# A transformer layer on one core: the last mixing step, one block's join and a group of GpSimd products placed elsewhere in the feed-forward tail

## The chip, the cores and the metric

The kernel runs on one core of a Trainium2 chip. The metric is the device time of one execution in microseconds (us). The kernel before took 1215.41 us, the median of three runs (1213.79 to 1216.22). Times inside the execution are us from the start of the profiled span. The engines are TensorE (PE; its weight loads PEld), VectorE (DVE), ScalarE (ACT), GpSimd (POOL) and SyncE (SP).

## What is computed

Cut to what matters here (x is 4 x 1024 x 128):

```python
x  = x + attention_block(layernorm(x))
x  = x + W2 @ gelu(W1 @ layernorm(x))        # both weights rounded to -1, 0, 1
# attention_block(x): res = x; xn = LN(x)
score = softmax(q k)                         # 4 batches x 16 heads, 1024 x 1024
out   = score @ v                            # per head 8 candidates (R) of 8 numbers
comp  = softmax over the 8 candidates of (out . Ws + a term of the query)
out   = (comp * out).sum(candidates)         # "mixing"
x2    = res + Wf out + bf
x3    = x2 + Wr2 relu(Wr1 LN(x2))            # the result of the block
```

## The kernel before

Attention works on 64 units, a unit being one head of one batch, in 16 groups of four (`SLOTS`). A unit has eight tiles `t` of 128 keys. In each tile TensorE computes the scores by columns (L1137), ScalarE their exponentials (L1262), TensorE the values (L1147), and the row maxima of a later unit are prepared by TensorE and VectorE (L1118, L1312). GpSimd adds pairs of exponential tiles (L1421) and starts the DMAs that fold them (L1426). They are the denominators, which TensorE sums in `den_bank` (L984). All four heads of a group are then mixed during the next group (`Mixing`, lines 297 to 405): logit product on GpSimd (L390), sums, denominators, query part, maxima and shift on VectorE (L335 to L359), exponentials on ScalarE (L405), totals, normalizers, weights on VectorE (L363 to L372), the weighted product on GpSimd (L398), and its sum into `att_all` on VectorE (L376). For the last group, the 16th, there is no next group, so this chain runs in the tail.

The tail (`feed_forward`, lines 1464 to 1734) works on eight blocks of 512 positions. A block is "joined" (`AttentionOutput`: copy L600, turn L522, take L608, project with Wf L613, add L621, then norm2: moments L548 to L555 on VectorE, root L560 on GpSimd, normalize L568 on VectorE), goes through the relu network (turn, `onT` L1661, hidden L1586, relu L1647, reduce L1596), is "fed" (L1686, L1688, then norm3 with the same lines), and goes through the ternary network (`x3nT_high` L1670, `x3nT_low` L1695, up L1564 and L1566, gelu L1641, down L1576, result L1703, store L1528). The work is a software pipeline of ten steps: step k joins block k, runs relu for block k - 1, feeds block k - 2 and ends block k - 3. Steps 1 to 3 are written out, steps 4 to 7 are a loop, steps 8 to 10 are written out.

Each engine runs its own list in order and waits on semaphores, so the order of the code is the schedule. Block 0 is joined ahead of the tail, during the last unit. In the last group, `(s, t)` names unit s of four and tile t; the fourth unit is s = 3. Both GpSimd products of the mixing are written to one buffer, `product`. What the prediction's steps touch: the table `MIXING` (L1707), the order inside `step` of each engine (L1542, L1600, L1650, L1719), `root` and `normalize` (L557 to L568), and the waits of the last group: before TensorE turns the output of the third unit it waits until VectorE has computed the two ternary scales (`ffw.scale_ready`), since both use `turn_bank`.

## Time and profile before

| | |
|---|---|
| median of three runs | 1215.41 us (1213.79 to 1216.22) |
| the profiled execution | 1213.6 us, of which its span 1211.5 us |
| granted TensorE clock, mean | 0.985 of full |
| busy PE / DVE / ACT / POOL | 1161.4 / 963.1 / 753.1 / 953.3 us |
| end of the last unit's matmuls, start of the tail | 1087.8 us |
| the tail, from there to the end | 123.7 us |

The time of the execution is 2.1 us more than its span, which counts from the first instruction to the last. The shares of busy time are nearly all attention; the change works on the last two units and on the tail, so what matters are the rows of 1060 us and later.

### The profile page before, as it was taken

How to read it: one execution, taken by the hardware profiler on the slowest of the kernel's cores; microseconds unless marked ns; L12 is line 12 of the kernel's file. 1: busy time of each engine (PE TensorE's matmuls, PEld its weight loads, DVE VectorE, ACT ScalarE, POOL GpSimd, SP SyncE). 2: the span in 40 equal slices, each digit the busy share in tenths (PEclk: the TensorE clock that was granted, in tenths of full speed). 3: DMA queues.
4: the chain of work that ended last, by engine and by line, in shares of the span. 5: the costliest groups of instructions: out<-in, count | busy, mean ns of one | idle time of the engine just before them, and what ended most of it. 6: DMA issues, size and time to landing. Idle time of an engine off the chain costs nothing.

```text
span 1211.5 us, 27634 instructions
## 1 busy us (share of the span) xinstructions
PE 1161.4 (96%) x8021; PEld 545.2 (45%) x8021; DVE 963.1 (79%) x2143; ACT 753.1 (62%) x1461; POOL 953.3 (79%) x564
## 2 busy tenths in 40 slices
PE   4899999999999999999999999999999999997897
PEld 2244444444444444444444444444444444435686
DVE  7876787888888887878788888788887878768874
ACT  4166667676666766666667676666666666664443
POOL 4387898989898898988898989898888878883321
...
DMA packets 55609, 106.84 MB, mean 88 GB/s; under 512 B 6132, under 2 KB 25044, under 8 KB 55572
## 3 DMA queue, kind: packets, MB, share of 16 engines
...
q14 instruction: 18, 0.15, 0.0%
...
## 4 chain that ended last, share of the span: by engine, by line
PE 80%; DVE 7%; issue 6%; POOL 2%; DMA 1%; ACT 1%; DVEq 1%; POOLq 0%; ACTq 0%
PE out_bank L1147 33%; PE row_bank L1118 17%; PE col_bank L1137 17%; PE den_bank L984 5%; DVE rowmax L1312 3%; PE turn_bank L993 2%; DVE att_all L376 2%; DMA q_op<-max_rows 1%; PE down_bank L1576 1%; PE turn_bank L241 1%; POOL norm_rstd L560 1%; DVE norm_normed L568 1%; PE den_bank L1001 1%; POOL x_all L1540 1%; DVEq L376 0%
## 5 line engine op out<-in xcount | busy, mean ns | idle before, releaser
L1312 DVE TENSOR_REDUCE rowmax<-row_bank 128x1 f32<-128x512 f32 x1024 | 662.3, 684 | 181.9 <-PE row_bank L1118 177.7
L1262 ACT ACTIVATE prob<-col_bank 128x512 f32<-128x512 f32 x1024 | 554.6, 594 | 263.3 <-PE col_bank L1137 262.3
L1147 PE MATMUL out_bank<-prob,v_op 128*64 128x512 f32 x2048 | 534.6, 594 | 0.2 <-ACT prob L1262 0.2
L1421 POOL TENSOR_TENSOR addend<-prob 128x1024 f32<-128x1024 f32 x128 | 323.0, 2524 | 46.6 <-ACT prob L1262 46.6
L1421 POOL TENSOR_TENSOR quad<-prob 128x1024 f32<-128x1024 f32 x128 | 334.9, 2617 | 17.2 <-ACT prob L1262 17.0
L1118 PE MATMUL row_bank<-k_op,q_op 72*64 72x512 bf16 x2048 | 326.7, 387 | 6.8 <-DVE rowmax L1312 4.8
L1137 PE MATMUL col_bank<-q_op,k_op 74*64 74x512 bf16 x2048 | 317.0, 382 | 2.5 <-DMA q_op<-max_rows 1.5
L1137 PEld LDWEIGHTS col_bank<-q_op,k_op 74*64 74x64 bf16 x2048 | 117.8, 109 | 245.7 <-ACT prob L1262 208.5
L1118 PEld LDWEIGHTS row_bank<-k_op,q_op 72*64 72x64 bf16 x2048 | 122.3, 109 | 146.7 <-DVE rowmax L1312 55.6
L1147 PEld LDWEIGHTS out_bank<-prob,v_op 128*64 128x64 f32 x2048 | 152.9, 136 | 67.4 <-issue 8.1
L1426 POOL DMA_DIRECT2D quad<-addend x128 | 112.5, 879 | 77.5 <-POOL addend L1421 72.9
L390 POOL TENSOR_TENSOR product<-mix_in,rows 128x2048 f32<-128x2048 f32 x16 | 77.0, 4815 | 2.0 <-DVE att_all L376 2.0
L560 POOL TENSOR_TENSOR norm_rstd<-norm_moment,minus_half 128x4 f32<-128x4 f32 x16 | 16.6, 1038 | 69.5 <-DVE norm_moment L555 69.4
L376 DVE TENSOR_REDUCE att_all<-product 128x256 f32 (+2 forms) x76 | 70.8, 934 | 0.1
L398 POOL TENSOR_TENSOR product<-mix_in,logit 128x2048 f32<-128x2048 f32 x16 | 60.9, 3805 | 3.7 <-DVE logit L372 3.7
L984 PE MATMUL den_bank<-quad,onehot 128*32 128x512 f32 x512 | 61.6, 598 | 0.0
L1010 ACT ACTIVATE outT<-out_bank 128x512 f32<-128x512 f32 x64 | 38.2, 597 | 33.1 <-PE out_bank L1147 33.1
L993 PEld LDWEIGHTS turn_bank<-identf,outT 128*128 128x128 f32 x256 | 26.8, 140 | 52.4 <-issue 52.4
L1249 ACT ACTIVATE max_rows<-turn_bank 16x128 bf16<-16x128 f32 x64 | 17.0, 266 | 48.6 <-PE turn_bank L1128 30.8
L993 PE MATMUL turn_bank<-identf,outT 128*128 128x128 f32 x256 | 42.0, 286 | 0.3 <-ACT outT L1010 0.3
L340 DVE TENSOR_REDUCE logit_bank<-product 128x32 f32<-128x256 f32 (+1 forms) x60 | 40.3, 672 | 0.0
L1015 ACT ACTIVATE mix_in<-turn_bank 128x512 f32 (+1 forms) x64 | 38.7, 605 | 0.3 <-PE turn_bank L993 0.3
...
## 6 DMA issues: line engine op xcount, KB each, us to landing
quad<-addend POOLq DMA_DIRECT2D x128, 512.0 KB, 5.4
...
q_op<-max_rows SPq DMA_DIRECT2D x64, 4.0 KB
```

The source lines that it names most:

```text
L376: last = self.nc.vector.tensor_reduce(self.res.att[:, ds(b * TB + first, end - first), ds(g * SLOTS * HD, SLOTS * HD)] .rearrange("p e (s ...
L390: pool.tensor_tensor(self.product[:, :, :, :].rearrange("p m r d -> p (m r) d"), self.values_of(G), again(self.res.rows[:, R_WS + QK:R_WS ...
L398: pool.tensor_tensor(self.product[:, :, :, :].rearrange("p m r d -> p (m r) d"), self.values_of(G), spread(self.logit[:, :, :].rearrange(" ...
L984: last = self.nc.tensor.matmul(self.den_bank[q:q + 32, :], self.onehot[:, slot, :], self.halves(self.quad[:, QUAD_SET[slot], k, :])[:, :, ...
L993: last = self.nc.tensor.transpose(self.turn_bank[:, c * P:(c + 1) * P], self.outT[:, c * P:(c + 1) * P], self.res.identf[:, :])
L1118: last = nc.tensor.matmul(row_bank[h][c * VW:(c + 1) * VW, :], q_op[slot][0:PROD_ROWS, t * P + c * VW:t * P + (c + 1) * VW], k_op[slot][0: ...
L1137: last = nc.tensor.matmul(col_bank[h][c * VW:(c + 1) * VW, :], k_op[slot][0:ROWS, t * P + c * VW:t * P + (c + 1) * VW], q_op[slot][0:ROWS, ...
L1147: last = nc.tensor.matmul(out_bank[ih * VW:(ih + 1) * VW, :], v_op[slot // 2][:, t, :], outs.halves(prob[:, t, :])[:, :, ih, :], start=(t ...
L1262: nc.scalar.activation(prob[:, t, h * HALF:(h + 1) * HALF], col_bank[h][:, :], ACT.Exp).then_inc(exp_done, 1)
L1312: nc.vector.tensor_reduce(rowmax[:, parity, t, h:h + 1], row_bank[h][:, :], AX.X, ALU.max).then_inc(max_done, 1)
L1421: pool.tensor_tensor(dst, prob[:, 2 * k, :], prob[:, 2 * k + 1, :], ALU.add).then_inc(pair_done, 1)
L1426: pool.dma_start(quad[:, QUAD_SET[slot], k, :], addend[:, k, :], accum_op=ALU.add).then_inc(quad_in[k], DMA)
```

## The change

Five things move, with nothing added to what is computed.

1. Block 0 is joined in unit 2 of the last group instead of unit 3: copy at (2,1), turn at (2,2), take at (2,3), project at (2,4), add and moments at (2,5), root at (3,0) ahead of the unit's pair sums, normalize at (3,1). It uses `den_bank` instead of `logit_bank`, and the denominators of unit 2 wait for the add.
2. The last group's mixing takes other places in the tail: everything from logit sums to shift at the end of step 2, exponentials in step 3, totals to weights behind `fed` in step 3, the output sums in two halves behind `fed` in steps 4 and 5. GpSimd's two products wait until norm2 of the step has been normalized.
3. VectorE's order in a step becomes: feed, mixing, join, normalize norm3, normalize norm2 (before: feed, norm3, join, norm2).
4. The fb2 bias of block k - 3 is added by GpSimd at the head of step k, instead of that of block k - 2 at the end.
5. The turned attention output goes to the other turn bank, so TensorE can turn it before VectorE has read the first bank; the turned norm2 now waits for `x3nT_low`. The loop over steps 4 to 7 is written out.

```diff
@@ Mixing.step @@
-            if end == TB:
+            if end == TB or (isinstance(G, int) and G == GROUPS - 1):
                 last.then_inc(self.att_done, 1)
@@ attention, tensor @@
+                            if s == 2 and last:
+                                pe.wait_ge(joined.x2_ready, 1)
...
-                        if last and (s, t) == (3, 0):
-                            pe.wait_ge(mix.weight_ready, GROUPS - 1)
-                            joined.turn(pe, 0, logit_bank)
+                        if last and (s, t) == (2, 2):
+                            pe.wait_ge(mix.den_ready, GROUPS - 1)
+                            joined.turn(pe, 0, outs.den_bank)
+                        if last and (s, t) == (2, 4):
+                            joined.project(pe, 0, outs.den_bank)
...
-                        if last and (s, t) == (3, 2):
-                            joined.project(pe, 0, logit_bank)
@@ attention, scalar @@
-                        if last and (s, t) == (2, 6):
+                        if last and (s, t) == (2, 1):
                             joined.copy(act, 0)
-                        if last and (s, t) == (3, 1):
-                            joined.take(act, 0, logit_bank)
+                        if last and (s, t) == (2, 3):
+                            joined.take(act, 0, outs.den_bank)
@@ attention, vector @@
-                        if last and (s, t) == (3, 3):
-                            joined.add(dve, 0, logit_bank)
+                        if last and (s, t) == (2, 5):
+                            joined.add(dve, 0, outs.den_bank)
+                        if last and (s, t) == (3, 1):
+                            joined.norm.normalize(dve, 0)
...
                             ffw.ternary(dve, 0, row_bank[0])
-                            joined.norm.normalize(dve, 0)
@@ attention, gpsimd @@
-                        if last and (s, k) == (3, 2):
+                        if last and (s, k) == (3, 0):
                             joined.norm.root(pool, 0)
@@ feed_forward, gpsimd @@
             def step(k):
+                if live(k - 3):
+                    add_fb2(k - 3)
                 if live(k - 2):
                     norm3.root(pool, k - 2)
                 if live(k):
                     norm2.root(pool, k)
-                if live(k - 2):
-                    add_fb2(k - 2)
-
-            def extra(k):
+                if k == 1:
+                    pool.wait_ge(norm2.ready, k + 1).then_inc(stood, 1)
+                    mix.logit_products(pool, G)
                 if k == 3:
+                    pool.wait_ge(norm2.ready, k + 1).then_inc(stood, 1)
                     mix.mix(pool, G)
-            mix.logit_products(pool, G)
@@ feed_forward, tensor @@
                 if live(k):
-                    if not isinstance(k, int) or k > 2:
-                        pe.wait_ge(x3nT_low_ready, k - 2)
-                    joined.turn(pe, k, turn_bank)
+                    if k > 1:
+                        pe.wait_ge(onT_ready, k - 1)
+                    joined.turn(pe, k, turn2_bank)
...
                 if live(k - 1):
-                    norm2.turn(pe, k - 1, turn2_bank)
+                    if k > 2:
+                        pe.wait_ge(x3nT_low_ready, k - 2)
+                    norm2.turn(pe, k - 1, turn_bank)
...
                 if live(k - 2):
+                    pe.wait_ge(onT_ready, k if live(k - 1) else N)
                     norm3.turn(pe, k - 2, turn_bank)
@@ feed_forward, scalar @@
+                if k == 3:
+                    mix.exps(act, G)
                 if live(k - 3):
                     gelu(k - 3)
...
-                if k == 2:
-                    mix.exps(act, G)
@@ feed_forward, vector @@
-            MIXING = {(1, "end"): ["logit sums"],
...
-                      (3, "end"): ["output"]}
+            MIXING = {(2, "end"): [("logit sums",), ("denominators",), ("logits over denominators",), ("query part",),
+                                   ("maxima",), ("shift",)],
+                      (3, "fed"): [("totals",), ("normalizers",), ("weights",)],
+                      (4, "fed"): [("output", 0, TB // 2)],
+                      (5, "fed"): [("output", TB // 2, TB)]}
...
             def step(k):
                 if live(k - 2):
                     fed(k - 2)
-                    mixing(k, 3)
+                mixing(k, "fed")
+                if live(k):
+                    joined.add(dve, k, mid_bank)
+                if live(k - 2):
                     norm3.normalize(dve, k - 2)
                 if live(k):
-                    joined.add(dve, k, mid_bank)
-                    mixing(k, 2)
                     norm2.normalize(dve, k)
```

The lines below are the lists of one engine, in order. VectorE at the change from unit 2 to unit 3 of the last group, before (`absum` are the sums of the ternary weights, `scale` their scales, `norm2` the norm of the joined block):

```order
L359 TENSOR_TENSOR logit_bank<-logit_bank,top 128x256
L363 TENSOR_REDUCE logit_bank<-logit_bank 128x32
L366 RECIPROCAL logit_bank<-logit_bank 128x32
L368 TENSOR_TENSOR total<-logit_bank,rden 128x32
L372 TENSOR_TENSOR logit<-logit_bank,total 128x256
L472 TENSOR_REDUCE absum<-row_bank1 128x1
L472 TENSOR_REDUCE absum<-row_bank0 128x1
L376 TENSOR_REDUCE att_all<-product 128x32 x2
L485 TENSOR_SCALAR scale<-turn_bank 128x2
L487 TENSOR_SCALAR scale<-turn_bank 128x2
```

VectorE at the same place in the changed kernel:

```order
L555 TENSOR_SCALAR norm2_moment<-norm2_moment 128x4
L363 TENSOR_REDUCE logit_bank<-logit_bank 128x32
L366 RECIPROCAL logit_bank<-logit_bank 128x32
L368 TENSOR_TENSOR total<-logit_bank,rden 128x32
L372 TENSOR_TENSOR logit<-logit_bank,total 128x256
L472 TENSOR_REDUCE absum<-row_bank1 128x1
L472 TENSOR_REDUCE absum<-row_bank0 128x1
L376 TENSOR_REDUCE att_all<-product 128x32
L568 TENSOR_SCALAR norm2_normed<-y_all,norm2_moment,norm2_rstd 128x128 x4
L376 TENSOR_REDUCE att_all<-product 128x32
L485 TENSOR_SCALAR scale<-turn_bank 128x2
L487 TENSOR_SCALAR scale<-turn_bank 128x2
```

The join of block 0, of which the first row here is the end, now stands between the shift (L359) and the totals (L363), and its normalize (L568) stands between the first two output sums (L376), ahead of the scales (L485, L487).

GpSimd from the weighted product of group 15 on, before:

```order
L398 TENSOR_TENSOR product<-mix_in,logit 128x2048
L1421 TENSOR_TENSOR addend<-prob 128x1024
L1426 DMA quad<-addend 128x1024
L1421 TENSOR_TENSOR quad<-prob 128x1024
L1421 TENSOR_TENSOR addend<-prob 128x1024
L1426 DMA quad<-addend 128x1024
L560 TENSOR_TENSOR norm2_rstd<-norm2_moment,minus_half 128x4
```

and in the changed kernel:

```order
L398 TENSOR_TENSOR product<-mix_in,logit 128x2048
L1424 TENSOR_TENSOR addend<-prob 128x1024
L1429 DMA quad<-addend 128x1024
L560 TENSOR_TENSOR norm2_rstd<-norm2_moment,minus_half 128x4
L1424 TENSOR_TENSOR quad<-prob 128x1024
```

The root (L560) stands right behind the DMA that follows the product, ahead of all four pair sums of unit 3, no longer between the second and the third.

GpSimd in steps 1 to 4 of the tail, before:

```order
L390 TENSOR_TENSOR product<-mix_in,rows 128x2048
L560 TENSOR_TENSOR norm2_rstd<-norm2_moment,minus_half 128x4
L560 TENSOR_TENSOR norm3_rstd<-norm3_moment,minus_half 128x4
L560 TENSOR_TENSOR norm2_rstd<-norm2_moment,minus_half 128x4
L1540 TENSOR_TENSOR x_all<-x_all,rows 128x512
L560 TENSOR_TENSOR norm3_rstd<-norm3_moment,minus_half 128x4
L560 TENSOR_TENSOR norm2_rstd<-norm2_moment,minus_half 128x4
L1540 TENSOR_TENSOR x_all<-x_all,rows 128x512
L398 TENSOR_TENSOR product<-mix_in,logit 128x2048
```

and in the changed kernel:

```order
L560 TENSOR_TENSOR norm2_rstd<-norm2_moment,minus_half 128x4
L390 TENSOR_TENSOR product<-mix_in,rows 128x2048
L560 TENSOR_TENSOR norm3_rstd<-norm3_moment,minus_half 128x4
L560 TENSOR_TENSOR norm2_rstd<-norm2_moment,minus_half 128x4
L1537 TENSOR_TENSOR x_all<-x_all,rows 128x512
L560 TENSOR_TENSOR norm3_rstd<-norm3_moment,minus_half 128x4
L560 TENSOR_TENSOR norm2_rstd<-norm2_moment,minus_half 128x4
L398 TENSOR_TENSOR product<-mix_in,logit 128x2048
L1537 TENSOR_TENSOR x_all<-x_all,rows 128x512
```

The logit product (L390) stands behind the first root of norm2 instead of ahead of it; the weighted product (L398) stands ahead of the fb2 sum of the block that was normalized in its step, which then opens step 4.

## Rows read from the trace of the kernel before

**Rows 1.** Busy time by stretch: stretch and length, busy PE, PEld, DVE, ACT, POOL, clock, DMA

```profile
1114.00:1134.00 20.00, 16.62 (x96) 14.18 (x96) 17.92 (x37) 10.40 (x16) 7.08 (x4) 0.86 0.05 14
...
1158.00:1170.00 12.00, 11.34 (x80) 9.86 (x80) 8.97 (x32) 6.18 (x10) 3.26 (x3) 1.00 0.08 22
```

**Rows 2.** Timeline, steps 6 and 8: start, duration, engine, line, tiles, count, idle before

```profile
1158.31 0.67 DVE L1686 TENSOR_TENSOR y_all<-mid_bank,y_all 128x512 f32 x1
...
1158.52 0.65 PE L522 MATMUL ff_turn_bank<-identf,att 128*128 128x128 f32 x4 [0.80 <-DVE x3nT_low L1695]
...
1161.62 1.02 POOL L560 TENSOR_TENSOR norm_rstd<-norm_moment,minus_half 128x4 f32<-128x4 f32 x1 [5.29 <-DVE norm_moment L555]
...
1162.68 1.12 DVE L568 TENSOR_SCALAR norm_normed<-x_all,norm_moment,norm_rstd 128x128 f32 x4 [1.13 <-POOL norm_rstd L560]
...
1167.20 1.26 POOL L1540 TENSOR_TENSOR x_all<-x_all,rows 128x512 f32 x1
...
1167.26 2.05 DVE L568 TENSOR_SCALAR norm_normed<-y_all,norm_moment,norm_rstd 128x128 f32 x4 [1.12 <-POOL norm_rstd L560]
...
1167.91 1.95 PE L1596 MATMUL mid_bank<-wr2T,hT 128*128 128x128 f32 x16
...
1182.71 0.50 PE L1564 MATMUL out_bank<-x3nT_high,w1T 128*128 128x512 f32 x1 [0.28 <-DVE x3nT_low L1695]
```

**Rows 3.** Timeline, units 2 and 3 of the last group

```profile
1067.18 2.67 POOL L1421 TENSOR_TENSOR quad<-prob 128x1024 f32<-128x1024 f32 x1
...
1068.55 0.42 DVE L372 TENSOR_TENSOR logit<-logit_bank,total 128x256 f32<-128x256 f32 x1
...
1069.52 4.01 POOL L398 TENSOR_TENSOR product<-mix_in,logit 128x2048 f32<-128x2048 f32 x1
...
1077.78 1.16 PE L613 MATMUL logit_bank<-qkvT,attT 128*128 128x128 f32 x8
...
1084.48 0.66 PE L993 MATMUL turn_bank<-identf,outT 128*128 128x128 f32 x4
...
1086.28 4.66 DVE L568 TENSOR_SCALAR norm_normed<-y_all,norm_moment,norm_rstd 128x128 f32<-128x128 f32 x4
...
1090.66 0.91 POOL L1426 DMA_DIRECT2D quad<-addend  x1 [0.58 <-POOL addend L1421]
```

**Rows 4.** The tile quad, 1075 to 1100 us: its DMAs from issue to landing

```profile
DMA to landing us min/median/max: 4.6/4.6/5.5
```

**Rows 5.** Timeline, steps 1 to 4 of the tail

```profile
1091.90 1.92 PE L613 MATMUL mid_bank<-qkvT,attT 128*128 128x128 f32 x8
...
1093.60 4.50 POOL L390 TENSOR_TENSOR product<-mix_in,rows 128x2048 f32<-128x2048 f32 x1 [2.03 <-DVE att_all L376]
...
1096.14 1.99 DVE L555 TENSOR_SCALAR norm_moment<-norm_moment 128x4 f32<-128x4 f32 x1
...
1098.51 1.92 PE L984 MATMUL den_bank<-quad,onehot 128*32 128x512 f32 x16
...
1100.30 2.27 DVE L340 TENSOR_REDUCE logit<-product 128x256 f32<-128x2048 f32 x1
...
1101.66 0.66 PE L522 MATMUL ff_turn_bank<-identf,att 128*128 128x128 f32 x4 [1.24 <-ACT att L600]
...
1110.60 1.01 POOL L560 TENSOR_TENSOR norm_rstd<-norm_moment,minus_half 128x4 f32<-128x4 f32 x1 [3.87 <-DVE norm_moment L555]
...
1110.88 0.43 DVE L359 TENSOR_TENSOR logit<-logit,top 128x256 f32<-128x256 f32 x1
...
1123.50 5.51 DVE L568 TENSOR_SCALAR norm_normed<-y_all,norm_moment,norm_rstd 128x128 f32<-128x128 f32 x4 [0.90 <-POOL norm_rstd L560]
...
1124.67 3.75 POOL L398 TENSOR_TENSOR product<-mix_in,logit 128x2048 f32<-128x2048 f32 x1
...
1130.13 3.97 DVE L376 TENSOR_REDUCE att_all<-product 128x256 f32<-128x2048 f32 x1
...
1134.01 0.69 DVE L1686 TENSOR_TENSOR y_all<-mid_bank,y_all 128x512 f32 x1
```

40 lines of the change are left out of this document (15 added, 25 removed).

## The prediction

> **What bounds the kernel now.** I read the busy time by stretch first, then the timeline of one quiet step, then that of the last two units and the first steps. In a quiet step (1158 to 1170 us) TensorE is busy 11.34 of 12 us and VectorE 8.97, at full clock; in 1114 to 1134 us TensorE is busy 16.62 of 20, partly at a clock of 0.86 in the mean, and VectorE 17.92 [rows 1]. So the quiet steps look bound by TensorE, and the stretch with the last mixing by VectorE.
>
> The timeline corrects the first half. VectorE feeds at 1158.31, GpSimd's root starts at 1161.62, VectorE normalizes at 1162.68 after 1.13 us of idling, joins, idles another 1.12 us for the second root, and its second normalize takes 2.05 instead of 1.12 us because GpSimd's fb2 sum (1.26 us) started 0.06 us ahead of it [rows 2]. Two more VectorE instructions end the step, and the next starts 12.13 us after the first: from 1134.01 to 1158.31 are two steps [rows 2, 5]. TensorE, from its turn at 1158.52 to its reduce, which starts at 1167.91 and takes 1.95 us less some 0.15 of overlap, has only 11.2 us of work, and waits 0.8 for VectorE. VectorE's waits for roots set the step.
>
> The costly places stand ahead of it. The feed at 1134.01 came 10.3 us after the normalize of 1123.50 began: this took 5.51 us, behind fb2 and the weighted product (3.75 us), and the output sum of 3.97 us followed at once [rows 5]. This is where the change has most to take.
>
> **Part 1, the quiet steps.** The root of norm3 (1.02 us) now lies beside the join and that of norm2 beside norm3's normalize (1.12 us), so both idle times of 1.13 and 1.12 us go. The fb2 sum is queued behind norm3's normalize of the step before, thus fires again as norm2 is normalized; I keep the 2.05 us. VectorE's chain is then about 9.9 us, and TensorE is what is late next: its turn of the attention output moves into the time in which it waited for `x3nT_low`, leaving 11.1 to 11.2 us a step. Gain 1.0 us each for steps 6 and 7, 2.1 with rounding. Step 8 now turns norm2 behind the wait instead of ahead: 0.4 us lost, but counted below, since I follow the times to the first up matmul of step 8, 1182.71 [rows 2]. From there on nothing changes.
>
> **Part 2, the join of block 0 in unit 2.** TensorE's transposes and projection (1.16 us, plus some 0.6) move from unit 3 to unit 2, net nothing. But they delay unit 2's later exponentials by 1.7 us, so GpSimd's quad sum of tiles 4 and 5 starts at 1068.9 instead of 1067.18, and it takes 2.67 us [rows 3]. VectorE's add for the join starts after the projection at about 1067.3 and reaches the small tensor_scalar of the moments 2.3 us later, inside that sum. This instruction is the kind that took 1.99 us beside the logit product [rows 5], until GpSimd was through. I therefore let it end at 1071.5. The weights, done at 1068.97 before, come 1.5 us later, 1073.0, and the weighted product at 1073.2, 3.7 us later than its 1069.52 [rows 3]. Behind it on GpSimd everything shifts: the root of block 0 comes at about 1080.7, the quad sum of unit 3 starts 1.0 us later, just ahead of VectorE's normalize, and a pair sum behind it. Before, the same normalize stood 3.90 of its 4.66 us behind two such sums [rows 3]. So it ends at 1087.5, the output sum and the scales at 1088.4. TensorE waits for the scales before it turns unit 2's output, which it did at 1084.48 [rows 3]: a new wait of 4.0 us. What is queued behind it is the last tile, hence all of the tail. The bound below is no wait, if the normalize slips in first.
>
> Is this lost? In part only. Before, TensorE also idled before block 0's turned norm (the 4.66 us normalize), and this wait goes: 1.7 us. And the last denominators need the DMA that GpSimd issued at 1090.66 and that lands 4.6 to 5.5 us later [rows 3, 4]. GpSimd now issues it at 1093.4 to 1094.0, landing up to 1099.5. The denominators took from 1098.51 to the turn of step 2 at 1101.66, thus 3.2 us [rows 5]; now 99.5 + 3.2 gives 1102.7. **Step 2 starts 1.0 us later than before.**
>
> **Part 3, steps 1 to 3.** Normalize(1) ends at 1099.6, and only then does the logit product of 4.50 us start [rows 5], to 1104.3. Before it lay 6 us earlier, and held one moments instruction. Now it holds VectorE's feed of block 0. Its second addition (L1688, x and y both in SBUF) is the disputed price. Lower bound: it isn't held, as the shift (L359, both operands in SBUF too) took its plain 0.43 us beside a root [rows 5]; then only the tensor_scalar behind it waits, and the join of block 2 starts at 1105.3, on TensorE's projection. Upper bound: held to 1104.3, and with 2.3 us of moments behind it the join starts at 1106.7. A root is a product of four columns, the logit product one of 2048 like the one that held the 1.99 us; by the size of GpSimd's instruction the second row is nearer, so I take held: 1.4 us here.
>
> The Trainium skill ("SBUF — State Buffer", section "Who interferes with whom") says the same of an instruction with two SBUF inputs: it contends with a GpSimd instruction that reads SBUF, and the second to issue blocks until the first is done. By it the upper bound is right, and the answer of 0.43 us beside a root speaks against its plain form; nothing in the sum above rests on it.
>
> From 1106.7: moments 2.3, root covered, norm3 and norm2 normalized (1.05 and 2.05 us), `x3nT_low` done at 1112.8; logit sums 2.27 us and denominators to 1115.3, which lets TensorE start up(0); the shift ends at 1117.5. All of this is VectorE's. Step 3: feed 3.1, totals to weights 1.5, join 2.4, two normalizes 2.1 (no fb2 beside them, the weighted product waits), result and low part 1.3, hence the feed of step 4 at **1127.95 against 1134.01: 6.1 us gained**. ScalarE's exponentials and gelus, TensorE's hidden and down lie beside it; they would be late by themselves only at 1126.7.
>
> **Part 4, steps 4 and 5.** The weighted product runs from 1126.9, fb2 right behind it, to 1131.9 (3.75 plus 1.26 us). The second addition of the feed would have come at 1128.7: held 3.2 us by the choice above (lower bound: 1.0 us, by the tensor_scalar alone). Then half of the output sum, 3.97/2 = 2.0 us, join, normalizes and so on: feed of step 5 at 1143.0, and with the other 2.0 us feed of step 6 at **1154.9, against 1158.31**. Of the 6.1 us 3.4 are left, since before these steps carried no mixing. With Part 1's 2.1 us the up matmul of step 8 comes at 1177.15 instead of 1182.71.
>
> **The sum.** -1.0 (to step 2), +7.1 (steps 2 and 3), -2.7 (steps 4 and 5), +2.1 (6 to 8): 5.5 us off the span of 1211.5, so 1206.0, and 1208.1 for this execution with its 2.1 us around the span. The median of the runs lies 1.8 us above the profiled execution; from 1215.4 it comes to 1209.9, which I predict.
>
> **The rivals.** (a) *The second addition isn't held.* Steps 2 to 5 are then 1.4 and 2.2 us shorter: 1206.3. For it: the 0.43 us row. (b) *GpSimd isn't late.* The moments of block 0 get through before the quad sum, the product starts by 1070, the DMA at 1090.7; step 2 starts at 1099.5, and the product and all behind it 4.2 us earlier: 1205.7. It needs under a microsecond of error in Part 2. (c) *The wait in unit 3 costs more*, behind two more pair sums of 2.3 us each. Of these 4.6 us about 1.0 are hidden, since TensorE waits for the last DMA anyway: 3.6 more, 1213.5, no change. (d) *Slower: the clock.* TensorE has long idle stretches in steps 1 to 3, and after one of them the eight passes of a projection took 1.92 us instead of 1.16 [rows 3, 5]; the granted clock of the window with the mixing was 0.86 [rows 1]. If TensorE stays at the lower of its two levels (1.2 GHz) through a whole step that has its full 11.2 us, this takes 1.65 times as long, 7.3 us more. One such step gives 1217.2, one and a third 1219.6; the gain is gone from three quarters of a step on. It decides where rows at the low clock run on through step 5 or 6; before, the window that held step 6 had the full clock [rows 1].
>
> **Chances.** Forecast 0.40, (a) 0.27, (b) 0.15, (c) 0.12, (d) 0.06. A change of 0.2%, 2.4 us, is about what a measurement of this kernel can tell from none. Faster takes the first three and a little of (c): 0.84; same 0.10; slower 0.06. The range from 1203.5 to 1214.0 leaves out (d), part of (c) and a case in which (a) and (b) join.
>
> **What would show it.** Right: steps 6 and 7 of 11.2 us with TensorE without gaps; a normalize of about 5.7 us in unit 3 and a TensorE gap of 4 us before the turn of unit 2's output; step 2's turn near 1102.7; an addition L1690 of 3 us or more in steps 2 and 4; the feeds of steps 4 and 6 near 1128 and 1155. Wrong: steps 6 and 7 still of 12.1 us (the chain is not what I say), or a time over 1213.

## The result and the profile after

| | before | changed |
|---|---|---|
| median | 1215.45 us (four runs, 1213.79 to 1216.22) | 1205.37 us (four runs, 1205.14 to 1205.60) |
| profiled execution, of which its span | 1213.60 / 1211.5 us | 1205.57 / 1203.8 us |
| mean granted clock of the profiled execution | 0.985 | 0.990 |

The ratio is 0.9919 with a 95% interval from 0.9902 to 0.9936: faster beyond the noise, though by less than 1%: 10.1 us between the medians and 7.7 us between the two profiled spans. The prediction was 1209.9 us, 5.5 us off the span. In a later series the same changed kernel had a median of 1206.52 us against 1214.85 (0.9930, 0.9915 to 0.9945), so 8 to 10 us is what the change is worth; the first series was a narrow one, as the experiments show.

The marks that the prediction set, with before (b) and what it forecast (f), in us from the start of the span:

| mark | b | f | after |
|---|---|---|---|
| output of unit 2 turned (L993) | 1084.48 | 1088.4 | 1087.81 |
| block 2 turned (first L522 of step 2) | 1101.66 | 1102.7 | 1101.94 |
| join of block 2 (L621) | 1108.09 | 1106.7 | 1105.70 |
| feed of step 4 | 1134.01 | 1127.95 | 1127.11 |
| feed of step 5 | 1146.17 | 1143.0 | 1140.82 |
| feed of step 6 | 1158.31 | 1154.9 | 1152.69 |
| end of the span | 1211.5 | 1206.0 | 1203.8 |

First the unit 3 of the last group. The timeline of the changed kernel, VectorE, GpSimd and TensorE together (start, duration, engine, line, operation, tiles; in brackets the idle time before it and what ended it):

```profile
1068.98 2.36 POOL L1424 TENSOR_TENSOR quad<-prob 128x1024 f32<-128x1024 f32 x1 [1.19 <-ACT prob L1264]
1069.66 1.71 DVE L555 TENSOR_SCALAR norm_moment<-norm_moment 128x4 f32<-128x4 f32 x1
...
1072.96 3.75 POOL L398 TENSOR_TENSOR product<-mix_in,logit 128x2048 f32<-128x2048 f32 x1 [1.62 <-DVE logit L372]
...
1081.24 2.64 POOL L1424 TENSOR_TENSOR quad<-prob 128x1024 f32<-128x1024 f32 x1
1081.59 5.46 DVE L568 TENSOR_SCALAR norm_normed<-y_all,norm_moment,norm_rstd 128x128 f32<-128x128 f32 x4 [4.22 <-POOL norm_rstd L560]
1083.56 2.63 POOL L1424 TENSOR_TENSOR addend<-prob 128x1024 f32<-128x1024 f32 x1
...
1087.56 0.15 DVE L487 TENSOR_SCALAR scale<-turn_bank 128x2 f32<-128x2 f32 x1
...
1087.81 0.63 PE L993 MATMUL turn_bank<-identf,outT 128*128 128x128 f32 x4 [2.64 <-issue]
...
1093.02 0.88 POOL L1429 DMA_DIRECT2D quad<-addend  x1 [0.59 <-POOL addend L1424]
```

The moments of block 0 (L555) stand beside the quad sum for 1.71 us, the weighted product comes 3.4 us later than in [rows 3], and the normalize (L568) starts 0.35 us behind one pair sum and ends behind two: 5.46 us. TensorE stands still for 2.64 us, until it turns unit 2's output at 1087.81. ("issue" means that the profile names no releaser; the second scale, L487, ended at 1087.71, and the kernel that normalizes later has no such gap, see Part 2.) This is the chain that was forecast. The turn comes 3.3 us later than before, where 4.0 was forecast, and the gap itself is 1.4 us shorter than the 4 us that the prediction named as its sign, in part since TensorE itself arrived 0.6 us later than before.

Steps 2 to 4 of the same timeline:

```profile
1098.97 4.53 POOL L390 TENSOR_TENSOR product<-mix_in,rows 128x2048 f32<-128x2048 f32 x1 [1.45 <-DVE norm_normed L568]
...
1099.52 4.53 DVE L1690 TENSOR_TENSOR x_all<-x_all,y_all 128x512 f32<-128x512 f32 x1
...
1105.70 0.69 DVE L621 TENSOR_TENSOR y_all<-mid_bank,y_all 128x512 f32<-128x512 f32 x1
...
1117.30 0.69 DVE L1690 TENSOR_TENSOR x_all<-x_all,y_all 128x512 f32<-128x512 f32 x1
...
1126.03 3.77 POOL L398 TENSOR_TENSOR product<-mix_in,logit 128x2048 f32<-128x2048 f32 x1 [1.43 <-DVE norm_normed L568]
...
1127.84 2.51 DVE L1690 TENSOR_TENSOR x_all<-x_all,y_all 128x512 f32<-128x512 f32 x1
1129.76 1.72 POOL L1537 TENSOR_TENSOR x_all<-x_all,rows 128x512 f32<-128x512 f32 x1
```

The disputed row is L1690. Alone it takes 0.69 us (1117.30). Beside the logit product it takes 4.53 and ends 0.55 us after the product; beside the weighted product it takes 2.51 and ends at 1130.35, again 0.55 us after the product's end at 1129.80. The fb2 sum (L1537), which GpSimd had queued directly behind the product, takes 1.72 us there instead of the 1.26 of [rows 2]: by these durations VectorE's addition went first, and fb2 was held. The join of block 2 (L621, 1105.70) follows without idle time on VectorE; TensorE's projection for it had ended at 1104.5.

A quiet step, VectorE with the turns of TensorE:

```profile
1152.69 0.67 DVE L1688 TENSOR_TENSOR y_all<-mid_bank,y_all 128x512 f32<-128x512 f32 x1
...
1156.25 0.69 DVE L621 TENSOR_TENSOR y_all<-mid_bank,y_all 128x512 f32<-128x512 f32 x1 [0.42 <-PE mid_bank L613]
...
1158.61 1.12 DVE L568 TENSOR_SCALAR norm_normed<-x_all,norm_moment,norm_rstd 128x128 f32<-128x128 f32 x4
...
1159.86 2.17 DVE L568 TENSOR_SCALAR norm_normed<-y_all,norm_moment,norm_rstd 128x128 f32<-128x128 f32 x4
1159.91 1.27 POOL L1537 TENSOR_TENSOR x_all<-x_all,rows 128x512 f32<-128x512 f32 x1
...
1163.76 0.69 DVE L1688 TENSOR_TENSOR y_all<-mid_bank,y_all 128x512 f32<-128x512 f32 x1 [0.46 <-PE mid_bank L1594]
```

Feed to feed is 11.07 us, where [rows 2] had 12.13; neither normalize waits for a root any more, and the idle times of VectorE in this step are ended by TensorE.

The busy time of the last stretch by windows of 15 us (columns: stretch and its length, busy PE, PEld, DVE, ACT and POOL, granted clock, DMA share, GB/s):

```profile
1085.00:1100.00 15.00, 11.11 (x71) 6.21 (x72) 13.04 (x30) 6.14 (x11) 9.78 (x7) 1.00 0.37 70
1100.00:1115.00 15.00, 9.00 (x62) 6.49 (x55) 14.08 (x33) 6.35 (x10) 6.81 (x4) 1.00 0.01 1
1115.00:1130.00 15.00, 13.46 (x91) 11.31 (x90) 13.79 (x41) 8.85 (x15) 6.04 (x4) 1.00 0.07 19
1130.00:1145.00 15.00, 12.88 (x89) 10.74 (x88) 13.86 (x43) 7.30 (x12) 5.78 (x5) 1.00 0.07 18
```

The clock is full throughout. From 1114 to 1134, where before had 0.86 in the mean [rows 1], the kernel before with its loop written out had 0.84 and the changed kernel 1.00, so this stretch differs with the order of the work. From 1085 to 1100 the clock differs from one execution of the same kernel to the next, as the first group of experiments shows.

### The profile page after: what moved, and what is told of

Its sections match the earlier page's. It is cut to its first block, busy times and chain, and to the rows that moved or that the text cites. A ratio compares the mean times of both kernels' runs of the same rounds, so it can differ in the third digit from the quotient of the medians.

```text
span 1203.8 us, 27468 instructions
## 1 busy us (share of the span) xinstructions
PE 1156.7 (96%) x8021; PEld 541.0 (45%) x8021; DVE 964.4 (80%) x2144; ACT 752.0 (62%) x1461; POOL 954.2 (79%) x564
## 4 chain that ended last, share of the span: by engine, by line
PE 84%; DVE 8%; issue 2%; ACT 1%; DMA 1%; POOL 1%; DVEq 1%; ACTq 0%; POOLq 0%
PE out_bank L1147 34%; PE col_bank L1137 18%; PE row_bank L1118 18%; PE den_bank L984 5%; DVE rowmax L1314 3%; PE turn_bank L993 2%; DVE att_all L376 2%; PE down_bank L1574 2%; DMA q_op<-max_rows 1%; PE turn_bank L241 1%; PE mid_bank L1594 1%; DVE x_all L1690 1%; PE den_bank L1001 1%; DVE norm_stats L548 0%; DVEq L376 0%
## 5 line engine op out<-in xcount | busy, mean ns | idle before, releaser
L390 POOL TENSOR_TENSOR product<-mix_in,rows 128x2048 f32<-128x2048 f32 x16 | 77.1, 4820 | 1.4 <-DVE norm_normed L568 1.4
L376 DVE TENSOR_REDUCE att_all<-product 128x256 f32 (+3 forms) x77 | 71.1, 924 | 1.4 <-POOL product L398 1.4
L398 POOL TENSOR_TENSOR product<-mix_in,logit 128x2048 f32<-128x2048 f32 x16 | 60.6, 3788 | 7.0 <-DVE logit L372 5.6
L560 POOL TENSOR_TENSOR norm_rstd<-norm_moment,minus_half 128x4 f32<-128x4 f32 x16 | 16.8, 1048 | 57.4 <-DVE norm_moment L555 57.4
L993 PEld LDWEIGHTS turn_bank<-identf,outT 128*128 128x128 f32 x256 | 26.8, 141 | 55.1 <-issue 55.1
L993 PE MATMUL turn_bank<-identf,outT 128*128 128x128 f32 x256 | 41.9, 287 | 2.9 <-issue 2.6
```

Source lines behind the costliest of these rows:

```text
L376: last = self.nc.vector.tensor_reduce(self.res.att[:, ds(b * TB + first, end - first), ds(g * SLOTS * HD, SLOTS * HD)] .rearrange("p e (s ...
L390: pool.tensor_tensor(self.product[:, :, :, :].rearrange("p m r d -> p (m r) d"), self.values_of(G), again(self.res.rows[:, R_WS + QK:R_WS ...
L398: pool.tensor_tensor(self.product[:, :, :, :].rearrange("p m r d -> p (m r) d"), self.values_of(G), spread(self.logit[:, :, :].rearrange(" ...
L993: last = self.nc.tensor.transpose(self.turn_bank[:, c * P:(c + 1) * P], self.outT[:, c * P:(c + 1) * P], self.res.identf[:, :])
```

## The experiments

Twelve more runs were made, one of them the changed kernel again. To keep the parts apart I use, beside the medians, one number from each profiled execution: the time from a fixed instruction that no part of the change touches, GpSimd's issue of its 121st of 128 folding DMAs (1034.09 before, 1034.45 after), to the end of the span (the "rest"), and from it to the join of block 1. "Clock" is the granted clock from 1085 to 1100 us. All columns but the median are read from one execution each.

| kernel | median | issue at | to join 1 | to join 2 | rest | rest against before | clock |
|---|---|---|---|---|---|---|---|
| before | 1215.45 | 1034.09 | 59.77 | 74.00 | 177.41 | | 0.89 |
| loop written out | 1213.92 | 1034.11 | 59.20 | 74.01 | 177.09 | -0.32 | 1.00 |
| changed | 1205.37 | 1034.45 | 59.51 | 71.25 | 169.35 | -8.06 | 1.00 |
| changed, again | 1206.52 | 1034.67 | 60.74 | 72.50 | 170.63 | -6.78 | 0.89 |
| join of block 0 back | 1204.93 | 1034.03 | 59.20 | 70.94 | 169.07 | -8.34 | 1.00 |
| normalize(0) late | 1204.31 | 1034.45 | 58.41 | 70.16 | 168.35 | -9.06 | 1.00 |
| fb2 late | 1206.29 | 1034.08 | 59.52 | 71.29 | 170.02 | -7.39 | 1.00 |
| product first | 1204.72 | 1036.19 | 61.84 | 72.33 | 170.51 | -6.90 | 0.77 |
| product after the feed | 1205.44 | 1033.65 | 61.81 | 72.76 | 170.85 | -6.56 | 0.77 |
| old mixing | 1209.48 | 1034.45 | 61.83 | 74.71 | 174.15 | -3.26 | 0.77 |
| order of the step only | 1207.65 | 1032.64 | 59.22 | 73.00 | 172.46 | -4.95 | 1.00 |
| normalize late, product first | 1203.43 | 1034.03 | 58.40 | 69.23 | 167.37 | -10.04 | 1.00 |
| normalize late, product after the feed | 1203.23 | 1033.47 | 58.42 | 69.21 | 167.33 | -10.08 | 1.00 |
| the same as product first, weighted product halved | 1202.76 | 1034.45 | 58.42 | 69.26 | 166.95 | -10.46 | 1.00 |

Kernels that agree in the instructions of a stretch agree there within 0.03 us, if the clock was the same. Where VectorE sets the pace they agree even at another clock: from join 2 to join 3 the nine executions with the spread mixing and fb2 in its new place take 15.33 to 15.35 us, with the clock from 1107 to 1114 us anywhere between 0.52 and 1.00. The median of before in the later series was 1214.65 (17 runs), 1215.21 (7) and 1214.85 (11).

### Is it the written-out loop, and why do the runs scatter?

The kernel before with steps 4 to 7 written out and nothing else (left out here: the conditions on `k` that follow from it):

```diff
...
-            with engine.Fori(LAG + 1, N) as k:
-                step(k)
-            for k in range(N, N + LAG):
+            for k in range(1, N + LAG):
                 step(k)
...
```

> The kernel before with only its loop over steps 4 to 7 written out. Theory: the loop costs nothing, VectorE's turn-round at its back edge (x3nT_low at 1169.84, the next feed at 1170.44) was as short as between two neighbours; span 1211.5 +- 0.5, time as before. Rival: the median of the changed kernel fell by 10.1 us but its profiled span by only 7.7, and the difference of 2 us is the loop (its runs scattered over 2.4 us, those of the changed kernel over 0.5): then this kernel is 1.5 to 2.5 us faster than before, with little scatter.

Measured 1213.92 us (twelve runs, 1212.74 to 1216.03), ratio 0.9998 (0.9989 to 1.0006). The loop costs nothing that can be told, and it isn't what makes the runs of before scatter.

The changed kernel was therefore timed again, in more rounds.

> The changed kernel itself, timed again in more rounds. Theory: its runs scatter by 2 to 3 us like those of before (1210.7 to 1214.1 in span), with the granted clock; the four runs of the comparison (1205.14 to 1205.60) were by chance all of the low kind. Then some of these runs are at 1207 to 1208.5, the median is 1205.2 to 1206.5, and of the 10.1 us between the medians 7.7 to 9.5 stay. Rival: the new order has taken the scatter away as well; then all runs are within 1205.0 to 1206.0 and the 10 us stay.

Measured 1206.52 us, 1204.72 to 1208.82 in six runs, ratio 0.9930. It scatters like before. Over the series of the experiments before has spans from 1210.7 to 1215.1 (35 runs, correlation with the mean granted clock -0.79) and the changed kernel from 1203.0 to 1207.1 (10 runs, -0.90). All ten taken together, the medians lie 1214.77 - 1205.59 = 9.2 us apart.

The two profiled executions of the changed kernel tell what the scatter is. TensorE in unit 3, first of the execution shown above and then of the second one:

```profile
1087.81 0.63 PE L993 MATMUL turn_bank<-identf,outT 128*128 128x128 f32 x4 [2.64 <-issue]
1088.37 0.62 PE L1137 MATMUL col_bank<-q_op,k_op 74*64 74x512 bf16 x4
...
1091.04 0.66 PE L522 MATMUL ff_turn_bank<-identf,att 128*128 128x128 f32 x4
```

```profile
1088.03 0.98 PE L993 MATMUL turn_bank<-identf,outT 128*128 128x128 f32 x4 [2.62 <-issue]
1088.94 1.06 PE L1137 MATMUL col_bank<-q_op,k_op 74*64 74x512 bf16 x4
1089.79 2.77 PE L1147 MATMUL out_bank<-prob,v_op 128*64 128x512 f32 x8
1092.50 0.66 PE L522 MATMUL ff_turn_bank<-identf,att 128*128 128x128 f32 x4
```

The second was 0.22 us late ahead of this place and is 1.46 us late behind it: after the same 2.6 us of standing still the same matmuls took 1.6 to 1.7 times as long (0.98 for 0.63, 1.06 for 0.62), and the clock of the 15 us was 0.89. Behind it both run in step to the end (1.28 us in the rest). Where the same place read 0.77 (three kernels with the same code up to there), block 1 was joined 2.3 us later. A second share of the scatter is older than anything changed here: the 121st issue lies anywhere from 1032.64 to 1036.19 us, and 3.2 us of it are there at the first such issue, which comes between 63.3 and 66.5 us. In the window from 35 to 60 us the fastest and the slowest start look like this ("order of the step only", then "product first"; columns as above):

```profile
35.00:60.00 25.00, 22.49 (x91) 6.23 (x93) 21.85 (x50) 4.37 (x9) 8.02 (x3) 0.59 0.32 99
60.00:65.00 5.00, 5.00 (x39) 2.38 (x37) 4.01 (x11) 2.67 (x6) 4.06 (x3) 1.00 0.07 13
```

```profile
35.00:60.00 25.00, 20.96 (x77) 5.51 (x79) 19.91 (x41) 3.10 (x7) 8.07 (x3) 0.56 0.35 104
60.00:65.00 5.00, 5.00 (x32) 1.93 (x30) 3.77 (x13) 2.40 (x5) 1.46 (x1) 0.82 0.00 0
```

The stretch at the low clock ends earlier in the one than in the other. So single profiled executions may differ by 3 us for reasons that no change made, and it pays to measure a tail from a mark close to it.

### Part 2: the join of block 0

The changed kernel with the join of block 0 back in unit 3, on `logit_bank`, and its normalize behind the scales (left out here: TensorE's, ScalarE's and GpSimd's parts move back likewise):

```diff
...
-                        if last and (s, t) == (2, 5):
-                            joined.add(dve, 0, outs.den_bank)
-                        if last and (s, t) == (3, 1):
-                            joined.norm.normalize(dve, 0)
+                        if last and (s, t) == (3, 3):
+                            joined.add(dve, 0, logit_bank)
...
                             ffw.ternary(dve, 0, row_bank[0])
+                            joined.norm.normalize(dve, 0)
...
```

> The changed kernel with the join of block 0 back in unit 3. Theory: the move gave nothing, its wait for the scales in unit 3 (3.3 us) took the place of the wait for the turned norm (1.7 us) and step 2 starts within 0.3 us of the same time in both kernels; span 1203.8 -0.7/+0.3 us. Rival: the earlier join is one of the sources of the gain, 1.7 us for the gap that it closes in step 1: span 1205.5 or more.

Measured 1204.93 us (1204.66 to 1207.18), ratio 0.9929 (0.9914 to 0.9944); rest 169.07, 0.28 less than the changed kernel. The theory holds: this part of the change gives nothing. It costs 0.3 us to the join of block 1 (59.51 against 59.20) as long as the clock stays up.

What is behind that 0.3 us? The changed kernel with block 0 normalized behind the scales instead of ahead of them, the join left where the change put it:

```diff
                             ffw.scales(dve, turn_bank)
+                            joined.norm.normalize(dve, 0)
...
-                        if last and (s, t) == (3, 1):
-                            joined.norm.normalize(dve, 0)
```

> The changed kernel with the normalize of block 0 behind the scales of the ternary weights (last unit, tile 2, instead of tile 1). Both theories: TensorE's wait before it turns unit 2's output goes, its last value matmul ends about 3.3 us earlier, near 1087.8. Theory: behind it step 2 waits for the last DMA of pair sums and VectorE for its feed behind the logit product, so only 0.3 to 0.9 us arrive at the end: span 1202.9 to 1203.5. Rival: the wait is on the path in full: span 1200.5.

Measured 1204.31 us (1203.27 to 1205.43), ratio 0.9918 (0.9904 to 0.9933); rest 168.35, 1.0 us less, just above the 0.3 to 0.9 us of the theory and far from the rival's full wait. TensorE turned unit 2's output at 1085.10, without the wait. So the wait that the prediction described is real, and is mostly hidden: of the 2.7 us that go at L993, 1.1 are left at the join of block 1, which now stands without idle time behind VectorE's own output sums. The denominators wait 0.44 us for the last folding DMA here, where the changed kernel doesn't wait for it at all.

There is a second effect. The clock between 1085 and 1100 was low in four of the six profiled executions with the join early and the normalize ahead of the scales, and in none of the four with the normalize behind them. Of the four with the join in unit 3 one had it (before). These are few executions: they suggest that the late normalize keeps the clock up here, and don't show it. A TensorE that stands still 2.6 us comes back at either clock, and so does one that stands still 1.7 us: with the join in unit 3 it waits 1.7 us for block 0's norm, and it came back at the low clock in before and at the full one in the other three.

Behind unit 3 the clock is another matter. From 1107 to 1114 it was below full in nine of the fourteen profiled executions. It was lowest, 0.52, in the kernel with the join back. Five microseconds of it, in the columns used above:

```profile
1110.00:1115.00 5.00, 5.00 (x26) 4.91 (x25) 4.83 (x9) 1.85 (x4) 0.00 (x0) 0.59 0.00 0
```

It cost nothing: from join 2 to join 3 this kernel took 15.35 us, the changed kernel at full clock 15.35. VectorE, busy 4.83 of the 5 us, sets this step.

### Part 3: the logit product and the second addition

Two variants of the changed kernel. In the first the logit product runs as soon as its inputs are there, ahead of norm2's root of step 1:

```diff
-                if k == 1:
-                    pool.wait_ge(norm2.ready, k + 1).then_inc(stood, 1)
-                    mix.logit_products(pool, G)
...
+            mix.logit_products(pool, G)
             steps(step)
```

> The changed kernel with the logit product of the last group started as soon as its inputs are there, as before, instead of behind the normalize of block 1. Theory (a GpSimd product holds VectorE's instructions that have two inputs in SBUF, and the tensor_scalar ones; the rest run beside it): it runs from 1093.8 to 1098.3 and holds only the moments of block 1, 2 us; the second addition of block 0's feed falls from 4.5 to 0.7 us, the join of block 2 starts 1.2 us earlier; span 1202.4 to 1202.9. Rival: the product behind the normalize is worth its place, since the normalize of block 1, now 2 to 3 us later, delays TensorE's turn: span 1205 or more.

Measured 1204.72 us (1203.51 to 1208.39), ratio 0.9914 (0.9897 to 0.9930). In the second it waits for the second addition itself:

```diff
                 if k == 1:
-                    pool.wait_ge(norm2.ready, k + 1).then_inc(stood, 1)
+                    pool.wait_ge(x3_ready, 1).then_inc(stood, 1)
                     mix.logit_products(pool, G)
```

> The changed kernel with the logit product behind the second addition of block 0's feed. Theory: that addition takes 0.7 us instead of 4.53, since nothing runs beside it, and now the small tensor_scalar of the moments behind it is held until the product ends, near 1104.9; the join of block 2 starts 0.6 us earlier, span 1203.0 to 1203.5. Rival: the addition is long for another reason (it reads what GpSimd last wrote, or x is busy): then it stays above 2 us.

Measured 1205.44 us (1204.38 to 1206.74), ratio 0.9921 (0.9905 to 0.9938). Both profiled executions had the clock at 0.77 in unit 3, so they are read from join to join. The second addition takes 0.69 us in both, 3.84 less than in the changed kernel. From join 1 to join 2 it was 11.74 us; it is 10.49 and 10.95 us. Of the 3.84 us only 0.8 to 1.25 arrive. The second kernel answers its rival: with nothing of GpSimd beside it the addition is short, so the product was the cause of its 4.53 us and not what it reads. The first kernel's span of 1206.7 us is what its rival had, but a start 1.7 us late and the clock at 0.77 are in it; from join to join it gained 1.25 us, where the theory had 1.2. The next experiments show where the rest of the 3.84 us is.

With the normalize late as well the clock stayed up in unit 3, and both can be read to the end (from 1107 to 1114 it was 0.76 and 0.81, where it costs nothing):

> Both: the normalize of block 0 behind the scales, and the logit product as soon as its inputs are there. Theory: VectorE is on the path from block 1's join on, so both add up: 2 us under the changed kernel, span 1201.6 to 1202.0. Rival: they hide each other behind the last DMA of pair sums, which neither moves: span 1202.6.

Measured 1203.43 us (1203.10 to 1203.82), ratio 0.9907 (0.9891 to 0.9924), rest 167.37: 1.98 us less than the changed kernel. Both gains add up, as the theory had it.

> The changed kernel with block 0 normalized behind the scales, and the logit product behind the second addition of block 0's feed instead of behind norm2's normalize. Theory: the second addition of step 2 takes 0.7 instead of 4.5 us and ends some 3 us earlier, but the join of block 2 waits for TensorE, and only 0.8 to 1.2 us arrive there: the same time as with the product placed first, median 1203.0 to 1203.9, span about 1201.4. Rival: with the root of norm2 no longer behind the product either, 2 to 3 us more arrive: 1201 to 1202.

Measured 1203.23 us (1202.54 to 1204.08), ratio 0.9906 (0.9892 to 0.9920), rest 167.33. Steps 1 and 2 of this one, VectorE, GpSimd and the projection on TensorE:

```profile
1097.23 0.69 DVE L1689 TENSOR_TENSOR x_all<-x_all,y_all 128x512 f32<-128x512 f32 x1
...
1098.22 4.52 POOL L390 TENSOR_TENSOR product<-mix_in,rows 128x2048 f32<-128x2048 f32 x1 [2.77 <-DVE x_all L1689]
...
1099.49 3.27 DVE L555 TENSOR_SCALAR norm_moment<-norm_moment 128x4 f32<-128x4 f32 x1
...
1100.48 1.13 PE L613 MATMUL mid_bank<-qkvT,attT 128*128 128x128 f32 x8
...
1102.68 0.68 DVE L621 TENSOR_TENSOR y_all<-mid_bank,y_all 128x512 f32<-128x512 f32 x1
```

The time came out as expected, but not for the reason that stood there. I had said that TensorE would set the join; its projection was done at 1101.6, and VectorE wasn't free before 1102.7. What it stood in is L555, the moments' tensor_scalar of four columns, which takes 0.17 us alone and 3.27 here, to the end of the product. With the product first it is the same instruction one block earlier, which took 3.31 us and ended at 1098.02, where the product of 4.82 us begun at 1093.17 ended. So the hold isn't gone in either; it has moved to the next instruction of a kind that can be held, and the gain is what lay between the two. This also explains the two kernels above: 3.29 us for L555 in step 2 of the one, 1.63 us in step 1 of the other, which alone came to wait for TensorE at join 2 (1.24 us).

### Parts 3 and 4: the places of the mixing

The changed kernel with the mixing steps, the exponentials and both GpSimd products at their old places, in the new order of the step:

```diff
-            MIXING = {(2, "end"): [("logit sums",), ("denominators",), ("logits over denominators",), ("query part",),
-                                   ("maxima",), ("shift",)],
-                      (3, "fed"): [("totals",), ("normalizers",), ("weights",)],
-                      (4, "fed"): [("output", 0, TB // 2)],
-                      (5, "fed"): [("output", TB // 2, TB)]}
+            MIXING = {(1, "end"): [("logit sums",)],
+                      (2, "fed"): [("denominators",), ("logits over denominators",), ("query part",)],
+                      (2, "joined"): [("maxima",), ("shift",)],
+                      (3, "fed"): [("totals",), ("normalizers",)],
+                      (3, "joined"): [("weights",)],
+                      (3, "end"): [("output", 0, TB // 2), ("output", TB // 2, TB)]}
...
```

> The changed kernel with the last mixing at its places of before (logit sums at the end of step 1, denominators to shift in step 2, totals to weights in step 3, the whole output sum at its end, GpSimd's products as soon as their inputs are there), within the new order of the step. Theory: most of the gain is the new order (two root waits of 1.1 us a step), the spread mixing gives the rest: step 3 is 18 to 19 us here against 10.5 and steps 4 and 5 are 1.8 and 0.8 shorter, in all 1.8 us slower than the changed kernel, span 1205.2 to 1206. Rival: the spread mixing is the main source, 4 us or more: span 1207.8 or above.

Measured 1209.48 us (1208.19 to 1210.38), ratio 0.9953 (0.9936 to 0.9969). Part of the distance to the changed kernel is the clock in unit 3. Without that part: rest behind join 2 99.44 us against 98.10, so 1.34 us; from join 1 to join 2 12.88 against 11.74, another 1.14 us. The spread mixing is worth 2.5 us in this pair, more than the 1.8 of the theory and less than the 4 us that the medians suggest. The rival's number came out, for a mixed reason.

With the join of block 0 back as well, what is left of the change is the order of the step, the place of fb2 and the turn banks:

> The changed kernel with the join of block 0 back in unit 3, the mixing and both GpSimd products at their old places: what is left of the change is the order inside the steps (norm3 normalized behind the join, fb2 at the head of the next step, the turn banks swapped). Theory: the quiet steps are 11.1 us instead of 12.1 (1.0 us each in steps 4 to 7, of which 4 and 5 carry no mixing here), the rest of the steps gains little: 3 to 5 us less than before, span 1206.5 to 1208.5, close to the run with the old mixing (1208.6 profiled, 1209.48 median), so 1208.5 to 1210.0 in the median. Rival: the order is worth only the 2.1 us of steps 6 and 7 that the prediction counted, so 1212 to 1213.5.

Measured 1207.65 us (1206.87 to 1208.78), ratio 0.9944 (0.9928 to 0.9961): more than either expectation allowed. The profiled execution began 1.45 us ahead of before at the 121st issue; counted from there it is 4.95 us shorter, at the upper end of the theory, and 4.6 us shorter than the kernel with only the loop written out, which had the full clock in unit 3 too. (The low clock of before cost 0.6 us at join 1, 59.77 against 59.20, and nothing any more at join 2, 74.00 against 74.01.) Its VectorE in steps 3 to 5:

```profile
1118.58 0.68 DVE L621 TENSOR_TENSOR y_all<-mid_bank,y_all 128x512 f32<-128x512 f32 x1
...
1121.26 1.11 DVE L568 TENSOR_SCALAR norm_normed<-x_all,norm_moment,norm_rstd 128x128 f32<-128x128 f32 x4
1122.28 5.51 DVE L568 TENSOR_SCALAR norm_normed<-y_all,norm_moment,norm_rstd 128x128 f32<-128x128 f32 x4
...
1128.91 4.08 DVE L376 TENSOR_REDUCE att_all<-product 128x128 f32<-128x1024 f32 x2
...
1135.96 0.68 DVE L621 TENSOR_TENSOR y_all<-mid_bank,y_all 128x512 f32<-128x512 f32 x1
```

The held normalize of 5.51 us and the output sum of some 4 us of [rows 5] are still there, and join 2 to join 3 takes 12.94 us instead of 11.75. Even so join 3 to join 4 takes 17.38 us instead of 19.60, join 4 to 5 takes 10.46 instead of 12.13, and the next two 11.1 each. The order of the step acts in the steps with mixing too. From this kernel to the one with only the join back (rest 172.46 to 169.07) the spread mixing gives 3.4 us. Both had the full clock in unit 3 and the same time to join 1 (59.22 and 59.20), so this is the better pair. Added up from the kernel with the loop written out: 4.6 us for the order of the step, 3.4 for the mixing, less 0.3 for the early join, 7.7 us in the rest.

### Part 4: the hold in step 4

The changed kernel with fb2 of block k - 2 behind norm2's normalize, so that it no longer stands beside a normalize:

```diff
-                if live(k - 3):
-                    add_fb2(k - 3)
                 if live(k - 2):
                     norm3.root(pool, k - 2)
                 if live(k):
                     norm2.root(pool, k)
+                if live(k - 2):
+                    if live(k):
+                        pool.wait_ge(norm2.ready, k + 1).then_inc(stood, 1)
+                    add_fb2(k - 2)
```

> The changed kernel with GpSimd's fb2 sum of block k - 2 behind the normalize of norm2 in step k. Both: this normalize takes 1.1 instead of 2.17 us in steps 2 to 7. Theory: VectorE sets steps 2, 4 and 5, TensorE steps 6 and 7, so 1.0 us each is gained in three steps, less 0.6 us in step 4, where the weighted product now starts 1.3 us later and holds VectorE's second addition longer: 2.0 to 2.6 us, span 1201.2 to 1201.8. Rival: TensorE sets all steps from 4 on, then at most 1 us: span 1202.8 or more.

Measured 1206.29 us (1205.05 to 1208.36), ratio 0.9938 (0.9922 to 0.9954), rest 0.67 us longer than the changed kernel: the theory fell, and the rival had not expected a loss either. Step 4 of its timeline:

```profile
1126.17 3.78 POOL L398 TENSOR_TENSOR product<-mix_in,logit 128x2048 f32<-128x2048 f32 x1
...
1126.74 3.75 DVE L1692 TENSOR_TENSOR x_all<-x_all,y_all 128x512 f32<-128x512 f32 x1
...
1137.68 1.04 PE L522 MATMUL ff_turn_bank<-identf,norm_normed 128*128 128x128 f32 x4 [2.80 <-DVE norm_normed L568]
...
1138.52 3.21 PE L1596 MATMUL mid_bank<-wr2T,hT 128*128 128x128 f32 x16
...
1141.77 0.69 DVE L1690 TENSOR_TENSOR y_all<-mid_bank,y_all 128x512 f32<-128x512 f32 x1 [1.69 <-PE mid_bank L1596]
```

Counted from the mark the feed was 0.7 us early, which fb2's move had freed in step 2 (join 2 to join 3 14.58 us instead of 15.35). But the weighted product now stands behind fb2 and began 0.5 us later, so the addition was held longer (3.75), TensorE stood still 2.80 us and came back at the low clock: its sixteen passes took 3.21 us instead of 1.95, and VectorE waited 1.69 us for them.

The last kernel takes the best so far (normalize late, product first) and halves the weighted product: the first half in step 3, the second behind the second addition of step 4.

```diff
+                if k == 4:
+                    pool.wait_ge(x3_ready, 3).then_inc(stood, 1)
+                    mix.mix_half(pool, G, 1)
                 if live(k - 2):
                     norm3.root(pool, k - 2)
...
                 if k == 3:
                     pool.wait_ge(norm2.ready, k + 1).then_inc(stood, 1)
-                    mix.mix(pool, G)
+                    mix.mix_half(pool, G, 0)
...
```

> The changed kernel with block 0 normalized behind the scales, the logit product first, and the weighted product in two halves: the first behind norm2's normalize in step 3, the second behind the second addition of step 4. Theory: the second addition of step 4 was held 1.8 us by the weighted product; now it takes 0.7 to 0.9 us, and since VectorE sets steps 3 to 5, all of it arrives: feed to feed 11.9 instead of 13.7 us in step 4, span 1199.5 to 1200.0, median 1201.4 to 1202.0. Rival: fb2, queued right behind the shorter half, holds the addition instead (1.3 us more), or TensorE, with 11.1 us of work a step, takes the rest: 0 to 0.6 us gained, median 1202.8 to 1203.5.

Measured 1202.76 us (1202.07 to 1204.25), ratio 0.9902 (0.9888 to 0.9917), rest 166.95. In step 4, VectorE and GpSimd (by the numbering of this kernel L1703 is the second addition, L568 the moments' tensor_scalar, L1549 fb2):

```profile
1125.86 0.71 DVE L1703 TENSOR_TENSOR x_all<-x_all,y_all 128x512 f32<-128x512 f32 x1
...
1128.15 1.53 DVE L568 TENSOR_SCALAR norm_moment<-norm_moment 128x4 f32<-128x4 f32 x1
...
1138.40 0.67 DVE L1701 TENSOR_TENSOR y_all<-mid_bank,y_all 128x512 f32<-128x512 f32 x1
```

```profile
1124.05 1.98 POOL L409 TENSOR_TENSOR product<-mix_in,logit 128x1024 f32<-128x1024 f32 x1 [1.42 <-DVE norm_normed L581]
1125.98 1.75 POOL L1549 TENSOR_TENSOR x_all<-x_all,rows 128x512 f32<-128x512 f32 x1
1127.68 1.97 POOL L409 TENSOR_TENSOR product<-mix_in,logit 128x1024 f32<-128x1024 f32 x1
```

The addition is free (0.71 us), as the theory had it, and it is fb2 that is held this time. But the second half begins 0.47 us ahead of the moments' tensor_scalar, which takes 1.53 instead of 0.17 us. Feed to feed, step 4 takes 13.27 us where the kernel without halves has 13.71 and the theory had 11.9: of the 1.8 us freed 1.4 went into the next hold, as in Part 3. The gain of 0.4 us is inside the scatter of the medians; it is shown by the trace alone. This is the fastest version that ran, 2.4 us below the changed kernel in the rest.

## Why the prediction was right in sign and short in size

**Part 1, right for the quiet steps.** Steps of 11.07 to 11.12 us, bound by TensorE, second normalize still 2.17 us beside fb2: as forecast, 1.0 us a step. What the sum doesn't show is that the same order also shortens steps 3 to 5 when the mixing stays where it was: alone it is worth 4.6 to 4.95 us of the tail. The prediction lists 2.1 us for it, in steps 6 to 8; the rest of it lies unseparated in the terms of steps 2 to 5. What the root waits, fb2's place and the turn banks give one by one no run separates, except that fb2 further back made it slower.

**Part 2, right in kind, 0.7 us too dear.** The chain from the late quad sum to TensorE's wait is in the trace row by row, 0.4 to 0.6 us earlier than forecast. Step 2 starts 0.3 us later than before instead of 1.0, and the early join as a whole costs 0.3 us. One step failed here: "landing up to 1099.5". It took the later end of [rows 4] for the last DMA. This was issued at 1093.02, took 4.5 us, and was there before TensorE asked; the denominators started right behind the reduce, at 1098.69, and block 2 was turned at 1101.94 instead of 1102.7. But this turn decides nothing further: the join of block 2 came at 1105.70, 1.2 us after TensorE's projection for it, when VectorE was through. Rival (b) had GpSimd not late; it fell, as GpSimd was 3.4 us late, and removing TensorE's wait gave 1.0. Rival (c), two more pair sums in the wait, did not occur.

**Part 3, right in kind, its sizes off.** The second addition was held to the end of the product, 4.53 us. Rival (a) fell with this row, and the run in which the product waits for the addition shows the cause. The Trainium skill ("SBUF — State Buffer", section "Who interferes with whom") says that an instruction with two SBUF inputs and a GpSimd instruction that reads SBUF block each other, the second to issue waiting for the first. The 4.53, 3.75 and 2.51 us rows agree, and so does fb2's 1.72 us behind the addition. They don't for GpSimd's smallest instruction: a root, which reads SBUF too, held nothing. Beside it a normalize took its 1.11 us (1108.04, root at 1108.21) and a multiplication with two SBUF inputs its 0.19 (L368, 1120.48, root at 1119.82), like the 0.43 us row of the prediction. The price of 1.4 us for it on the path was taken against a lower bound in which "only the tensor_scalar behind it waits"; that is just what happened when the addition was freed (3.27 and 3.29 us), and 0.8 to 1.0 us came of it. Two sizes were off. Block 1's normalize ended at 1098.67 instead of 1099.6, so the product ended at 1103.50 instead of 1104.3. And from the end of the held addition (1104.05) to the join were 1.65 us, where the sum had 2.3: this is the length of a join with its moments, and behind the addition only the moments are left. The join of block 2 came 1.0 us early by both, the feed of step 4 still 0.84 us, at 1127.11.

**Part 4, mis-sized.** Step 4 took 13.71 us instead of 15.05. The sum let its addition wait for the product and then for fb2, until 1131.9, "fb2 right behind it", 3.95 us behind the start of the feed. It ended at 1130.35, 3.24 us behind it: VectorE's waiting addition went in between the two GpSimd instructions, and fb2 was the one to wait. That is 0.7 us. From there to the next feed 10.47 us went by and not 11.1; the forecast comes out so if the moments are again counted with 2.3 us for 1.65. Step 5 took 11.87 us, 11.9 by forecast. So the whole difference between the 5.5 us forecast and the 7.7 us of the spans is there by the feed of step 5: 0.8 us in steps 1 to 3, 0.7 for fb2's place and 0.6 in the rest of step 4. The mechanism was right, and these terms of the sum were mis-sized.

**The median, wrong.** I added 1.8 us since the median of before lay that much above its profiled execution. For the changed kernel the difference was -0.2 us. The offset is not a constant of the kernel: it is where in a scatter of 3 to 4 us the one profiled execution happened to fall, and before's was on the low side. This is most of the second half of the miss (1209.9 against 1205.37): 2.0 us, with 2.2 from the spans and 0.3 from what lies around the span, 2.1 us before and 1.8 after; the kernel with only the loop written out has 1.8 as well, so those 0.3 belong to the loop. By the median alone rivals (a), 1206.3, and (b), 1205.7, came nearer than the forecast, though neither happened. What decides against them are the rows of the addition and of the weighted product, not the time.

**Rival (d), not decisive, but present.** No step of the changed kernel went through at the low clock, and where kernels near it had it from 1107 to 1114 it cost nothing, since VectorE set the step. Yet the clock takes 1.2 to 2.3 us in unit 3, in some executions and not in others, and behind the wait that the change itself put there. The prediction priced the wait by its length alone.
